# Rotating the heads before normalising them, and new orders for the pieces of three passes

## The chip, the cores and the metric

One core of a Trainium2 chip runs the whole program in one launch. The time is device microseconds of that core. Engines: PE (TensorE), DVE (VectorE), ACT (ScalarE), POOL (GpSimd), SP (SyncE, which issues DMAs).

## What is computed

A decoder of two layers over x of 32 batch items, 112 tokens, width 256, with a context of 375 tokens for each item. Each sublayer reads a layernorm of x and is added to x:

```python
x = x + _L0_attn_ref(_layernorm(x), ...)            # 16 heads of 16, 4 key heads, q and k rms-normed and rotated, causal
x = x + _L0_xattn_ref(_layernorm(x), ctx_1024, ...) # 16 heads of 64, causal, over the first 112 context tokens
x = x + _L0_ffn_ref(_layernorm(x), ...)             # 256 to 1024 to 256, with a low-rank term of one token
x = x + _L1_attn_ref(_layernorm(x), ...)            # 8 heads of 128 over latents of width 32
x = x + _L1_xattn_ref(_layernorm(x), ctx_1024, mask, ...)  # 16 heads of 16 over 375 context tokens
x = x + _L1_ffn_ref(_layernorm(x), ...)             # mixture: 2 of 4 encoder layers for each item

def _rms_norm(x): return x * rsqrt(mean(square(x), axis=-1) + 1e-05)
def _apply_rope(x, cos, sin):
    x1, x2 = x[..., :d], x[..., d:]
    return concatenate([x1 * cos - x2 * sin, x2 * cos + x1 * sin], axis=-1)
```

The norm's factor is one number for each token and head, so it commutes with the rotation. The output is x, as f32. TensorE's operands are f32, but for a few small bf16 ones.

## The kernel before

The program has three passes over the batch. The first computes layer 0's self-attention and cross-attention and stores x in DRAM. The second does layer 0's FFN, layer 1's self-attention and cross-attention and the gate. The third goes through 64 pairs of item and expert, sorted by expert. One item (112 tokens on partitions) is a unit of work.

Each pass has four **lanes** (s = 0 to 3) with buffers and semaphores of their own. A lane takes eight items in the first two passes and sixteen in the third. A **round** is one item of every lane (106.6 us in pass 1, 170.6 in pass 2; 61.8 in pass 3, where it is called a group). The lanes run offset against each other, so that one lane's softmax lies beside another's matmuls. In PSUM each lane has two banks of its own.

On each engine a lane's work on an item is written as a generator, `batch(s, rd)`, cut into **pieces** by `yield`. What runs next on an engine is set by strings of digits: `ORDER["pe1"]` is the order of PE's pieces in the first pass, `"dve2"` of DVE's in the second, and so on for `sp`, `act` and `pool` (from L59). A digit is the lane whose next piece is issued; a 4 is a piece of one-time work beside the lanes (on PE the folding of weights). `run_order` (from L168) walks a string:

```python
    for mark in order:
        s = int(mark)
        ...
        if next(runs[s], "over") == "over":
            runs.pop(s)
```

Each engine runs its instructions strictly in that order. A piece that waits for a semaphore holds back all that is behind it on its engine. The strings repeat the same digits for each steady round.

The names that matter below:

- **Pass 1.** PE: transposes of normed x, of the rotated heads and of ON (L400), q, k and v in one (L410), scores (L463), transposes of the output (L481), projection of the transposed OT (L489), cross-attention (from L406). DVE: layernorm (L665 to L667), KX, a bias added to cross-attention keys (L684), sums of squares by head (L688, L689), **the rope piece** (L690 to L703: QKN holds q and k of 20 heads, SQ is scratch, R shares its buffer with ON), QM, masked queries (L708), the causal mask as a product (L714, PT), division of the output by the sums (L718, L719, ON), maxima (L747) and softmax product (L753, L754). POOL: `inverse_root`, a power of -0.5, one value by token for layernorm or 20 for the heads (L775, rstd). ACT: copies of transposes (OT by L547), exponentials (L570, L591).
- **Pass 2.** PE: transposes (L906), projections (L919), the FFN (L927, L931, L946, L948), transposes of the context (L957), layer 1's self-attention (L1017, L1028, transposes of probabilities L1035), layer 1's cross-attention: scores in eight pieces (L1068) whose maxima DVE takes (L1328), maxima transposed (L1072), scores computed again the other way round (L1083, L1089), output (L1098, L1105), gate (L1116). DVE: softmax product of self-attention (L1302, L1303). ACT: exponentials (L1182, L1202), OT copies (POT, L1209, L1210).
- **Pass 3.** PE: transposes of x (L1558), q, k and first FFN matrix (L1564), v (L1582), scores (L1598), transposes of probabilities (L1611), o (L1619), its projection (L1626), second FFN matrix (L1642). DVE: start of an item (L1780) with its masked queries BQM (L1783), residual (L1801), layernorm (L1760 to L1762) and normalising (L1766 to L1770), maxima (L1791) and product (L1796). ACT: exponentials (L1677). When the expert changes, its weights come by DMA (Bwexp, Brexp).

Of the kernel before, what the change touches and what calls it, by code (L numbers as in the profile page):

```python
# [9 lines left out]
ALU = mybir.AluOpType  # L10
# [3 lines left out]
B, T, D = 32, 112, 256  # L14
LC, KT3, KP = 375, 3, 125
C2 = D // 128
H = 16
# [23 lines left out]
def offsets(parts):  # L41
    at, out = 0, {}
    for name, w in parts:
# [16 lines left out]
    "pool2": ("332200113201230122233323010011021301222333230100110213012223332301001102130122233323010011021301"  # L60
            "2223332301001102130122233323010011021301222333230100110213012301"),
    "dve2": ("332233220011332232001123230012123233230231230231203123230201310101010101010101201232223332233322"
            "013010001113230011232300212313232302312302312031232302013101010101010101012012322233322333220130"
            "100011132300112323002123132323023123023120312323020131010101010101010120123222333223332201301000"
            "111323001123230021231323230231230231203123230201310101010101010101201232223332233322013010001113"
            "230011232300212313232302312302312031232302013101010101010101012012322233322333220130100011132300"
            "112323002123132323023123023120312323020131010101010101010120123222333223332201301000111323001123"
            "230021231323230231230231203123230201310101010101010101201232223332233322013010001113230011232300"
            "2123132323023123023120312323020131010101010101010120123233010101"),
    "sp2": ("230132012233230011012233230011012233230011012233230011012233230011012233230011012223330001112301"),  # L70
    "pe2": ("332233220333132222323233223202312300110011201023123023201300131123023123010123230230123012312003"
            "123101230123012301230123012301232013220101320123012301201322301220123013013301330123232233200113"
            "023123001100201023131213012023130023110231230101232302301230123120031231012301230123012301230123"
            "012320132201013201230123012013223012201230130133013301232322332001130231230011002010231312130120"
# [118 lines left out]
def build(nc, x, ctx, mask, wa, ca, ra, up, we, re_, gb, kc, kb, rtc, out, xmid, lg, mrow, sel, nb=B):  # L193
    with ExitStack() as es:
# [49 lines left out]
        with ExitStack() as phase:  # L244
# [361 lines left out]
            def _(dve):  # L606
# [48 lines left out]
                def batch(s, rd):  # L655
# [1294 lines left out]
```

## Time and profile before

| | |
|---|---|
| median of three runs | 3372.88 us (3371.21 to 3380.98) |
| profiled execution | 3381.32 us |
| its span | 3379.8 us |
| mean granted clock | 0.946 |
| PE busy | 3066.6 us, 91% |
| first pass | from 21 to 909 us |
| second pass | 914 to 2307 us |
| third pass | 2321 to 3369 us |

The profile is of one execution. Its span leaves 1.5 us of the execution's own time outside. PE's busy time includes stretches in which the clock granted to it is at half. A wait is listed with the engine and line that ended it. Of three executions in the table's first row, the profiled one is nearest the longest.

### The profile page before, as it was taken

To read this page: it belongs to the slowest core of one execution; us is meant where nothing else is said; L and a number is where in the kernel's file an instruction comes from. 1 tells how busy PE (TensorE), PEld (TensorE's weight loads), DVE (VectorE), ACT (ScalarE), POOL (GpSimd) and SP (SyncE) were. 2 spreads that over 40 slices of the span, in tenths; PEclk is the share of its full clock that TensorE was granted. 3 is DMA by queue.
4 is the path that set the end of the run, shared out by engine and by line. 5 is a ranking of instruction groups with operands and counts; after the bars stand their busy time and mean duration, and the time that the engine had idled before them with its cause. 6 is when DMAs were issued, how large, how long until landed. Compare 5 with 4: busy or idle time off the path is not lost. (4 is left out here: it accounts for less than half of the span.)

```text
span 3379.8 us, 81462 instructions
## 1 busy us (share of the span) xinstructions
PE 3066.6 (91%) x31387; PEld 2439.9 (72%) x31387; DVE 2044.4 (60%) x6892; ACT 1934.5 (57%) x6463; POOL 397.0 (12%) x457
## 2 busy tenths in 40 slices
PE   7999999999797979797989897975999989899998
PEld 5777777777575757575757575754888878788886
DVE  3676666666546464646464646453677766767775
ACT  2665566656444545454545454543677767677775
POOL 2111211122000000000000000100111111111111
PEclk9999999999898989898989898986999999999999
DMA  3000000000110101010101010005111022020100
GB/s 117 16 16 15 12 12 16 15 16 17 43 40 9 32 9 33 9 32 9 32 9 32 9 32 9 9 7 194 19 18 18 16 61 59 17 62 14 18 16 9
DMA packets 63706, 95.69 MB, mean 28 GB/s; under 512 B 6962, under 2 KB 58754, under 8 KB 61778
## 3 DMA queue, kind: packets, MB, share of 16 engines
q1 hardware_dynamic: 54946, 82.74, 7.7%
q0 software_dynamic: 8368, 7.70, 1.9%
q8 instruction: 248, 4.06, 0.5%
q14 instruction: 144, 1.18, 0.1%
HBM read 72.04 MB, written 18.37 MB: 27 GB/s over the span
## 5 line engine op out<-in xcount | busy, mean ns | idle before, releaser
L1564 PE MATMUL bps<-BXT,Bwexp 128*128 128x112 f32 x3072 | 378.6, 280 | 4.7 <-ACT BXT L1694 2.6
L1564 PEld LDWEIGHTS bps<-BXT,Bwexp 128*128 128x128 f32 x3072 | 365.4, 196 | 17.9 <-ACT BXT L1694 6.0
L1677 ACT ACTIVATE BPT<-bps,Blow 112x112 f32<-112x112 f32 x1024 | 350.4, 438 | 12.1 <-DVE Blow L1792 12.1
L1328 DVE CUSTOM_DVE_ANT_0 PON<-pps,PMR 112x375 f32<-112x375 f32 x512 | 252.2, 546 | 139.1 <-PE pps L1068 138.1
L1202 ACT ACTIVATE PPT<-pps,mcol 125x896 f32<-125x896 f32 x192 | 183.8, 1004 | 189.6 <-PE pps L1089 189.5
L1677 ACT ACTIVATION_READ_ACCUMULATOR BPT<-bps,Blow 112x1 f32 x1024 | 275.4, 292 | 0.0
L1642 PE MATMUL bps<-Bwexp,BPT 128*112 128x256 f32 x1024 | 237.7, 380 | 0.0
L775 POOL TENSOR_TENSOR rstd<-var,nhalf 112x1 f32<-112x1 f32 (+1 forms) x96 | 154.7, 1614 | 705.6 <-DVE var L667 536.3
L1363 POOL TENSOR_TENSOR Prstd<-Pvar,nhalf 112x1 f32<-112x1 f32 x128 | 72.7, 568 | 1237.8 <-DVE Pvar L1232 1237.0
L591 ACT ACTIVATE PT<-PT,low 112x112 f32<-112x112 f32 x512 | 190.8, 376 | 25.5 <-DVE low L750 25.0
L1642 PEld LDWEIGHTS bps<-Bwexp,BPT 128*112 128x112 f32 x1024 | 173.7, 176 | 39.5 <-ACT BPT L1701 2.6
L1068 PE MATMUL pps<-PKT,PQM 32*112 32x375 f32 x1024 | 132.1, 587 | 64.5 <-DVE Pmx L1328 55.8
L1701 ACT ACTIVATE BPT<-bps,Bwexp 128x112 f32<-128x112 f32 x512 | 138.5, 426 | 67.0 <-PE bps L1564 67.0
L1841 POOL TENSOR_TENSOR Brstd<-Bvar,nhalf 112x1 f32<-112x1 f32 x128 | 87.3, 682 | 716.6 <-DVE Bvar L1762 716.6
L1240 DVE TENSOR_TENSOR PX<-PX,pps 112x256 f32<-112x256 f32 x96 | 40.0, 417 | 177.1 <-PE pps L977 93.4
L1791 DVE TENSOR_REDUCE Bmx<-bps 112x8 f32<-112x896 f32 x128 | 138.7, 1084 | 6.6 <-PE bps L1598 6.5
L1796 DVE TENSOR_TENSOR BPT<-BPT,Brec 112x896 f32<-112x896 f32 x128 | 139.8, 1092 | 4.4
L747 DVE CUSTOM_DVE_ANT_0 PT<-ps,constb 112x112 f32<-112x112 f32 x512 | 104.5, 270 | 61.8 <-PE ps L509 61.7
L1611 PE MATMUL bps<-const,BPT 112*112 112x112 f32 x1024 | 119.4, 266 | 22.8 <-ACT BPT L1677 18.9
L406 PEld LDWEIGHTS ps<-CT,wa_sb 128*128 128x128 f32 x1024 | 124.9, 196 | 12.9 <-issue 5.5
L1611 PEld LDWEIGHTS bps<-const,BPT 112*112 112x112 f32 x1024 | 104.6, 137 | 41.0 <-issue 31.0
L927 PE MATMUL pps<-PXT,Pwa_sb 128*128 128x112 f32 x1024 | 128.6, 279 | 5.7 <-ACT PCT L1150 5.7
(307 smaller groups left out, 7063.0 us busy)
## 6 DMA issues: line engine op xcount, KB each, us to landing
Bwexp<-in_we SPq DMA_DIRECT2D x7, 2311.0 KB, 22.2
PCX<-in_ctx SPq DMA_DIRECT2D x24, 375.0 KB
out<-BY POOLq DMA_DIRECT2D x64, 112.0 KB, 3.0
BXIN<-xmid SPq DMA_DIRECT2D x61, 112.0 KB, 2.0
Bwexp<-in_we SPq DMA_DIRECT2D x7, 770.0 KB, 4.6
Brexp<-in_re SPq DMA_DIRECT2D x7, 672.0 KB, 9.5
XIN<-in_x SPq DMA_DIRECT2D x32, 112.0 KB
CX<-in_ctx SPq DMA_DIRECT2D x32, 112.0 KB
```

Source lines behind the costliest of these rows:

```text
L591: m = A(PT[s][:, h, :], PT[s][:, h, :], ACT.Exp, bias=low[s][:, h:h + 1], accum_out=sums[s][:, h:h + 1])
L775: g.tensor_tensor(rstd[s][:, 0:n], var[s][:, 0:n], nhalf[0:T, 0:n], ALU.pow).then_inc(rstd_ready[s], 1)
L1068: m = mm(bank[k][i][0:T, 0:LC], QM[k][g, c, v, :], KT[k][g, c, :], start=True, stop=True)
L1202: A(PT[s][0:KP, k, :, :].rearrange("p (i v) q -> p i (v q)", i=2), PS[s][0:KP, :, 0:QW], ACT.Exp, bias=mcol[:, k, bass.ds(rd + s * quarter ...
L1328: m = v.tensor_tensor_reduce(out=ON[s][0:T, i * LC:(i + 1) * LC], in0=bank[s][i][0:T, 0:LC], in1=MR[s][:, :], scale=1.0, scalar=-3.0e38, o ...
L1564: m = mm(o[:, j * T:(j + 1) * T], wt[:, c, n0 + j * 128:n0 + (j + 1) * 128], rhs[:, c, :], start=(c == 0), stop=(c == 1))
L1611: m = transpose(bank[s][i][0:T, v * T:(v + 1) * T], PT[s][0:T, 8 * c + 4 * i + v, :], ident[0:T, 0:T])
L1642: m = mm(b0[0:T, 0:D], HT[s][:, mt, :], W(s, "l2", FT)[:, mt, :], start=(mt == 0), stop=(mt == FT - 1))
L1677: m = A(PT[s][0:T, h, :], bank[s][i][0:T, v * T:(v + 1) * T], ACT.Exp, scale=0.25, bias=low[s][:, h:h + 1], accum_out=sums[s][:, h:h + 1])
L1701: m = A(HT[s][:, mt, :], bank[s][g][:, j * T:(j + 1) * T], ACT.Relu, bias=wc(s, "b1")[:, mt:mt + 1])
L1791: chained(v.tensor_reduce(mx[s][:, eight], PS[s][0:T, :, 0:QW].rearrange("p i (v k) -> p i v k", v=4), AX_X, ALU.max))
L1796: v.tensor_tensor(PT[s][0:T, eight, :], PT[s][0:T, eight, :], rec[s][:, eight].unsqueeze(2).to_broadcast((T, 8, T)), ALU.mult).then_inc(so ...
```

## The change

Two things. First, in pass 1, DVE's rope piece: the heads are rotated as they are, before the norm's factor is known; the factor is multiplied in last, and the wait for it stands just before that. The piece has six operations before and after.

```diff
                     t.wait(sq_ready[s])
-                    t.wait(rstd_ready[s])
                     q3 = QKN[s][:, :].rearrange("p (h d) -> p h d", h=20)
-                    chained(v.tensor_tensor(q3, q3, rstd[s][:, 0:20].unsqueeze(2).to_broadcast((T, 20, 16)), ALU.mult))
-
                     t3 = SQ[s][:, :].rearrange("p (h d) -> p h d", h=20)
                     v.tensor_tensor(t3[:, :, 0:8], q3[:, :, 8:16], sin[:, 0:8].unsqueeze(1).to_broadcast((T, 20, 8)), ALU.mult)
                     chained(v.tensor_tensor(t3[:, :, 8:16], q3[:, :, 0:8], sin[:, 8:16].unsqueeze(1).to_broadcast((T, 20, 8)), ALU.mult))
                     chained(v.tensor_tensor(q3, q3, cos.unsqueeze(1).to_broadcast((T, 20, 16)), ALU.mult))
-                    v.tensor_tensor(R[s][:, 0:D], QKN[s][:, 0:D], SQ[s][:, 0:D], ALU.add)
+                    chained(v.tensor_tensor(q3, q3, t3, ALU.add))
+                    t.wait(rstd_ready[s])
+                    v.tensor_tensor(R[s][:, 0:D].rearrange("p (h d) -> p h d", h=H), q3[:, 0:H, :],
+                                    rstd[s][:, 0:H].unsqueeze(2).to_broadcast((T, H, 16)), ALU.mult)
                     v.tensor_tensor(R[s][:, D:2 * D].rearrange("p (g r d) -> p g r d", g=4, r=4),
                                     q3[:, 16:20, :].unsqueeze(2).to_broadcast((T, 4, 4, 16)),
-                                    t3[:, 16:20, :].unsqueeze(2).to_broadcast((T, 4, 4, 16)), ALU.add).then_inc(rope_ready[s], 1)
+                                    rstd[s][:, 16:20].unsqueeze(2).unsqueeze(3).to_broadcast((T, 4, 4, 16)), ALU.mult).then_inc(rope_ready[s], 1)
```

Second, all strings of `ORDER` but `pool3` have new digits, of the same length and with each lane's digits as often as before. Two lines of one of them:

```diff
     "pe2": (
...
-            "231300231102312301012323023012301231200312310123012301230123012301230123201322010132012301230120"
...
+            "013213123102312301012323023012301231200312310123012301230123012301230123201322010132320123201230"
```

Three places of the new orders follow. A digit behind a name is the lane.

DVE in a steady round of pass 1, from the place right behind the sums of squares of lane 1 (the rope piece of lane 1 and the ON of lanes 2 and 3). Before:

```order
L714 TENSOR_TENSOR PT3<-PT3,const 112x896 x2
L708 TENSOR_TENSOR QT0<-ps0,hm2 128x224 x2
L694 TENSOR_TENSOR QKN1<-QKN1,rstd1 112x320
L697 TENSOR_TENSOR SQ1<-QKN1,const 112x20x8
L698 TENSOR_TENSOR SQ1<-QKN1,const 112x20x8
L699 TENSOR_TENSOR QKN1<-QKN1,const 112x320
L700 TENSOR_TENSOR ON1<-QKN1,SQ1 112x256
L701 TENSOR_TENSOR ON1<-QKN1,SQ1 112x256
L718 RECIPROCAL rec2<-ps2 112x16
L719 TENSOR_TENSOR ON2<-ps2,rec2 112x256
L718 RECIPROCAL rec3<-ps3 112x16
L719 TENSOR_TENSOR ON3<-ps3,rec3 112x256
```

and with the change, where the rope piece begins with the rows of SQ1 from QKN1 and const, and ends with those that read rstd1:

```order
L714 TENSOR_TENSOR PT2<-PT2,const 112x896 x2
L708 TENSOR_TENSOR QT0<-ps0,hm2 128x224 x2
L718 RECIPROCAL rec3<-ps3 112x16
L719 TENSOR_TENSOR ON3<-ps3,rec3 112x256
L694 TENSOR_TENSOR SQ1<-QKN1,const 112x20x8
L695 TENSOR_TENSOR SQ1<-QKN1,const 112x20x8
L696 TENSOR_TENSOR QKN1<-QKN1,const 112x320
L697 TENSOR_TENSOR QKN1<-QKN1,SQ1 112x320
L699 TENSOR_TENSOR ON1<-QKN1,rstd1 112x256
L701 TENSOR_TENSOR ON1<-QKN1,rstd1 112x256
L718 RECIPROCAL rec2<-ps2 112x16
L719 TENSOR_TENSOR ON2<-ps2,rec2 112x256
```

The division for lane 3 has moved from behind the rope piece to ahead of it, and the operations that read rstd1 are its last two. In the other three lanes the rope piece now stands directly behind the sums of squares.

PE in pass 2, at the end of a steady round, from the transposes of the last output of layer 1's cross-attention (PON) of lane 2 on. Before:

```order
L906 MATMUL pps<-const,PON 128x112 x2
L1116 MATMUL pps<-const,PXO 128x1 x2
L1083 MATMUL pps<-PMXT,msel 125x112 x16
L1089 MATMUL pps<-PQM,PKT 125x224 x8
L906 MATMUL pps<-const,PXN 128x112 x2
L919 MATMUL pps<-Pwz_sb,POT 112x256 x2
L1083 MATMUL pps<-PMXT,msel 125x112 x16
L1089 MATMUL pps<-PQM,PKT 125x224 x8
L946 MATMUL pps<-PXT 96x112 x2
L948 MATMUL pps<-PXN,const 32x64 x4
```

and with the change:

```order
L906 MATMUL pps<-const,PON 128x112 x2
L1116 MATMUL pps<-const,PXO 128x1 x2
L919 MATMUL pps<-Pwz_sb,POT 112x256 x2
L906 MATMUL pps<-const,PXN 128x112 x2
L1083 MATMUL pps<-PMXT,msel 125x112 x16
L1089 MATMUL pps<-PQM,PKT 125x224 x8
L946 MATMUL pps<-PXT 96x112 x2
L948 MATMUL pps<-PXN,const 32x64 x4
L1116 MATMUL pps<-const,PXO 128x1 x2
L927 MATMUL pps<-PXT,Pwa_sb 128x112 x8
```

The projection L919 (lane 3's) and the transposes of PXN (lane 2's, the start of its FFN) stood behind the first scores L1083 and L1089 after the gate product L1116; they now stand ahead of them.

PE in pass 3, in the middle of a group. Before:

```order
L1558 MATMUL bps<-const,BXIN 128x112 x2
L1582 MATMUL bps<-Bwexp,BXT 112x256 x2
L1564 MATMUL bps<-BXT,Bwexp 128x112 x8
L1626 MATMUL bps<-Bwexp,BKT 112x256 x2
L1582 MATMUL bps<-Bwexp,BXT 112x256 x2
L1611 MATMUL bps<-const,BPT 112x112 x8
L1598 MATMUL bps<-BKT,BQM 112x112 x16
L1558 MATMUL bps<-const,BPT 128x112 x2
L1619 MATMUL bps<-BPT,BV 32x112 x16
```

and with the change:

```order
L1582 MATMUL bps<-Bwexp,BXT 112x256 x2
L1558 MATMUL bps<-const,BXIN 128x112 x2
L1626 MATMUL bps<-Bwexp,BKT 112x256 x2
L1564 MATMUL bps<-BXT,Bwexp 128x112 x8
L1611 MATMUL bps<-const,BPT 112x112 x8
L1582 MATMUL bps<-Bwexp,BXT 112x256 x2
L1558 MATMUL bps<-const,BPT 128x112 x2
L1619 MATMUL bps<-BPT,BV 32x112 x16
L1598 MATMUL bps<-BKT,BQM 112x112 x16
```

The scores L1598 (lane 0's) stood ahead of the transposes of BPT (lane 3's) and of o, L1619 (lane 2's); they now stand behind both, and the projections L1582 and L1626 and the transposes L1558 ahead of them have changed places. On DVE the normalising of lane 3 (L1766 to L1770), which stood behind the start of lane 0's item with its BQM, stands ahead of it now.

## Rows read from the trace of the kernel before

**Rows 1.** The page: its head, busy time by engine, granted clock in 40 slices.
```profile
span 3379.8 us, 81462 instructions
...
PE 3066.6 (91%) x31387; PEld 2439.9 (72%) x31387; DVE 2044.4 (60%) x6892; ACT 1934.5 (57%) x6463; POOL 397.0 (12%) x457
...
PEclk9999999999898989898989898986999999999999
```

**Rows 2.** Windows: span, PE, PEld, DVE, ACT, POOL busy, clock, DMA share, GB/s.
```profile
21.20:143.20 122.00, 108.13 (x952) 86.92 (x953) 72.97 (x266) 60.78 (x188) 20.87 (x14) 0.94 0.09 33
249.80:356.40 106.60, 104.30 (x962) 81.76 (x961) 71.67 (x269) 65.72 (x204) 19.34 (x13) 1.00 0.05 15
...
1263.00:1433.60 170.60, 152.66 (x1704) 113.25 (x1700) 90.10 (x368) 82.66 (x204) 12.71 (x20) 0.92 0.07 21
...
2508.50:2570.30 61.80, 59.64 (x627) 52.14 (x626) 45.80 (x109) 46.95 (x202) 8.82 (x12) 1.00 0.10 17
```

**Rows 3.** PE's waits, second pass, 1263 to 1433.6: total us, times, longest.
```profile
PE pps L1068 <- DVE Pmx L1328: 7.0, 6, 2.8
PE pps L1035 <- DVE PPT L1303: 2.6, 2, 2.5
PE pps L1083 <- ACT PPT L1202: 2.3, 3, 1.1
```

**Rows 4.** PE's waits, first pass, 249.8 to 356.4.
```profile
PE ps L400 <- DVE ON L719: 1.0, 2, 0.7
PE ps L489 <- ACT OT L547: 0.5, 1, 0.5
PE ps L463 <- ACT PT L570: 0.4, 1, 0.4
```

**Rows 5.** PE's waits, third pass, 2508.5 to 2570.3.
```profile
PE bps L1611 <- ACT BPT L1677: 1.3, 2, 1.0
PE bps L1598 <- DVE BQM L1783: 0.9, 1, 0.9
```

**Rows 6.** DVE's timeline, first pass: start us, us, operation [idle before it].
```profile
249.84 1.09 DVE L754 TENSOR_TENSOR PT<-PT,rec 112x896 f32<-112x896 f32 x1
...
296.57 0.49 DVE L694 TENSOR_TENSOR QKN<-QKN,rstd 112x320 f32<-112x320 f32 x1 [1.47 <-POOL rstd L775]
```

**Rows 7.** POOL's timeline, first pass.
```profile
248.90 4.06 POOL L775 TENSOR_TENSOR rstd<-var,nhalf 112x20 f32<-112x20 f32 x2 [10.90 <-DVE var L689]
...
268.12 3.54 POOL L775 TENSOR_TENSOR rstd<-var,nhalf 112x20 f32<-112x20 f32 x1 [2.57 <-DVE var L689]
...
292.15 4.31 POOL L775 TENSOR_TENSOR rstd<-var,nhalf 112x20 f32<-112x20 f32 x1 [5.74 <-DVE var L689]
```

**Rows 8.** DVE's timeline, second pass.
```profile
1364.45 1.09 DVE L1303 TENSOR_TENSOR PPT<-PPT,Prec 112x896 f32<-112x896 f32 x1
```

**Rows 9.** PE's timeline, second pass, end of a round.
```profile
1419.31 0.68 PE L1083 MATMUL pps<-PMXT,msel 32*125 32x112 bf16 x16 [1.13 <-ACT PPT L1202]
```

**Rows 10.** Windows, columns as in rows 2: stretches of the second pass.
```profile
1360.70:1370.90 10.20, 6.91 (x43) 3.92 (x44) 8.67 (x40) 5.89 (x28) 0.00 (x0) 0.50 0.01 2
1381.20:1391.40 10.20, 8.73 (x83) 6.18 (x83) 4.28 (x15) 2.68 (x5) 0.00 (x0) 0.50 0.01 2
1418.70:1425.50 6.80, 6.19 (x66) 4.64 (x70) 2.44 (x11) 3.17 (x7) 1.28 (x3) 0.50 0.15 38
```

**Rows 11.** PE's timeline, second pass: one place of two successive rounds, and their ends.
```profile
1017.71 0.90 PE L1068 MATMUL pps<-PKT,PQM 32*112 32x375 f32 x8 [1.00 <-DVE Pmx L1328]
...
1092.57 0.41 PE L906 MATMUL pps<-const,PXN 112*128 112x112 f32 x2
...
1187.43 0.90 PE L1068 MATMUL pps<-PKT,PQM 32*112 32x375 f32 x8 [1.00 <-DVE Pmx L1328]
...
1263.00 0.41 PE L906 MATMUL pps<-const,PXN 112*128 112x112 f32 x2
```

**Rows 12.** DVE's timeline, third pass.
```profile
2554.26 0.80 DVE L1783 SCALAR_TENSOR_TENSOR BQM<-bps,Bwexp,hm 128x224 f32<-128x224 f32 x2
```

More of the change, by code:

```diff
@@ new lines @@
+    "dve1": ("323132142333222324103001132210003120332230301320123210021310030210123333101333220223122200100200"
+            "011113311220312133223030132012321002131003021012333310133322022312220010020001111331122031213322"
+            "303013201232100213100302101233331013332202231222001002000111133112203121332230301320123210021310"
+            "030210123333101333220223122200100200011113311220312133223030132012321002131003021012333310133322"
+            "022312220010020001111331122031213322303013201232100213100302101233331013332202231222001002000111"
+            "133112203121332230301320123210021310030210123333101333220223122200100200011113311220312133223030"
+            "1320123210021310030210123101021011"),
@@ new lines @@
+    "sp1": ("320132013332220001113201333222000111320133322200011132013332220001113201333222000111320133322200"
+            "01113201333322220000111133220011"),
+    "act3": ("321032103210321032312301320120130332223332221103210032312313100203213302213210310310202121032100"
+            "323123131002032133022132103103102021210321003231231310020321330221321031031020212103210032312313"
+            "100203213302213210310310202121032100323123131002032133022132103103102021210321003231231310020321"
+            "330221321031031020212103210032312313100203213302213210310310202121032100323123131002032133022132"
+            "103103102021210321003231231310020321330221321031031020212103210032312313100203213302213210310310"
+            "202121032100323123131002032133022132103103102021210321003231231310020321330221321031031020212103"
+            "210032312313100203213302213210310310202121032100323123131002032133022132103103212020131201302301"
+            "23131002032133022120101010110100"),
@@ new lines @@
+    "dve3": ("321032103231201302103332223332120112003232321312010330310122203130132021121000323232131201033031"
+            "012220313013202112100032323213120103303101222031301320211210003232321312010330310122203130132021"
+            "121000323232131201033031012220313013202112100032323213120103303101222031301320211210003232321312"
+            "010330310122203130132021121000323232131201033031012220313013202112100032323213120103303101222031"
+            "301320211210003232321312010330310122203130132021121000323232131201033031012220313013202112100032"
+            "323213120103303101222031301320211210003232321312010330310122203130132021121000323232131201033031"
+            "0122203130132022113012300232131210033031012220313012021011001100"),
```

150 lines of the change are left out of this document (63 added, 87 removed).

## Prediction

> **What bounds the kernel now.** I read the page first: the span is 3379.8 us, PE is busy 3066.6 us of it (91%), DVE 60%, ACT 57% [rows 1]. The slices of the granted clock show 9, but swing between 9 and 8 in the second pass (and 6 once, at its end). So TensorE is the bound, and there are three ways to gain: to fill a gap in front of a matmul, to raise the clock, or to do less. The change does none of the last: it leaves the work as it is.
>
> Next the view by windows, one steady round of each pass [rows 2]. A first-pass round takes 106.6 us with PE busy 104.30, so 2.3 us are idle; the clock is 1.00. A second-pass round takes 170.6 us with PE busy 152.66 at a mean clock of 0.92: 17.9 us idle. A third-pass group (four items) takes 61.8 us with 2.2 idle, clock 1.00. The first round of the first pass takes 122.0 us with 13.9 idle. There are seven steady rounds in pass 1, eight rounds in pass 2 and sixteen groups in pass 3. The chance for pass 2 is the largest, but most of its idle time belongs to DVE: of PE's waits, 7.0 us are for the row maxima of L1328, and 2.6 us (once 2.5) for the softmax product of L1303 [rows 3].
>
> Then PE's waits in the same rounds, which say what the new orders can fill: 1.0 us before the transposes of ON (twice), 0.5 before the projection of OT and 0.4 before L463 in pass 1 [rows 4]; 2.3 us before L1083, for the exponential of L1202, in pass 2 [rows 3]; 0.9 us before the scores L1598, for the masked queries BQM, and 1.3 before L1611 in pass 3 [rows 5].
>
> **Pass 1: the rotation and the orders.** The rope piece had six operations and has six. One 320-wide product by the factor (0.49 us, L694) goes, one 320-wide sum comes; the last two change a sum into a product of the same output size. I cost the work at nothing. What moves is the wait: before, DVE stood 1.47 us for POOL in front of L694 and then needed 2.4 us to the end of the piece, which begins at 296.57 [rows 6]; now four operations (about 1.5 us) run ahead of the wait and two (0.85 us) behind it. The rotated heads come 1.5 us sooner after POOL's result. POOL's power takes 3.54 us alone [rows 7], so where the rope stands right behind the sums of squares, as in the new order for three lanes, DVE still waits some 2 us in the middle of it; behind it queue the residual, the layernorm and the maxima. Followed through the new order, none of these is late for PE, since DVE is busy only 71.7 of 106.6 us. The order also puts ON of lane 3 ahead of lane 1's rope; it was behind it. So PE's 1.0 us for ON goes, and of the 0.5 and 0.4 behind it I take a little: **-1.1 us a round**, bounds 0 (the new stall takes as much) and -2.3 (all idle time), seven rounds: **-8**. In the first round the fold's pieces are spread anew among those of the lanes; of 13.9 idle I take **-2**, bounds 0 and -4.
>
> Can the rotation run beside POOL's power at all? The product L754, with two SBUF inputs, ran for 1.09 us from 249.84 [rows 6], inside the 3.54 us of the power that began at 248.90 (the first of the two in that row); the same shape took 1.09 us in L1303 with POOL idle [rows 8]. So DVE was not held. But the power that began at 292.15, beside mask products of DVE already running, took 4.31 us, 0.8 more than alone [rows 7]. I go by L754, and keep the other as a rival. The Trainium skill ("SBUF — State Buffer", section "Who interferes with whom") speaks against this part: a DVE instruction with two SBUF inputs and a GpSimd instruction that reads SBUF share a port, and whichever is there first shuts the other out wholly until it is done. By that rule pass 1 would give some 6 us less than my term; the trace contradicts it at L754 and fits it at 292.15.
>
> **Pass 2: the gap.** The DVE-bound score stage keeps its order but for one exchange (the reciprocal and product of lane 0 before a maximum), worth some tenths, in front of which PE waits 2.5 us [rows 3]. At the end of the round, lane 3's projection and lane 2's transposes now stand before the next scores L1083. PE's wait of 1.13 us for L1202 [rows 9] gets work in it: with a tenth or two elsewhere **-1.25 us a round**, bounds 0 and -2.3 (all waits for L1202 before L1083 [rows 3]).
>
> **Pass 2: the clock.** Three stretches a round run at a granted 0.50 (1.2 instead of 2.4 GHz): 10.2, 10.2 and 6.8 us [rows 10]. The first lies in the score stage, where DVE is busy 8.7 of 10.2 us, so PE's rate matters little. The third lies in dense work: PE busy 6.19 of 6.8. At full rate that work would take half: 3.1 us. It begins at 1418.7, within the gap before L1083 [rows 9], after a score stage in which PE had waited again and again. With the gap filled and the stage behind it reordered the stretch may go. How a small gain fares is shown by one round: lane 1's maxima came 169.72 us after the last time (1187.43 against 1017.71) and the end of the round 170.43 after it (1263.00 against 1092.57) [rows 11]. Against the usual 170.6 the round was 0.9 early and ended only 0.2 early: the slow stretches took back over three quarters. So of the two gains together (3.1 + 1.25) I take back 1.0, most of the gap's part, and have **-3.4 us a round**; seven rounds, since the last has no successor to overlap: **-24**. Bounds: 0 (all taken back), and -9 a round (the second slow stretch, PE busy 8.73, goes too: 4.4 more).
>
> **Pass 3.** Lane 3's second projection, lane 3's transposes and lane 2's o are now ahead of the scores L1598 of lane 0, and DVE's normalisation of lane 3 is ahead of lane 0's masked queries. In the old order BQM is written from 2554.26 for 0.80 us [rows 12] and PE waits 0.9 for it [rows 5]. PE now has about 1.5 us of work moved ahead of them, and DVE delays BQM by 0.4 us: the gap fills, **-0.9 us a group**. The 1.0 us of L1611 for L1677 stays [rows 5]. Eleven of the groups are regular, the others are those of weight changes and both ends: **-10**, bounds 0 and -24 (1.5 by 16).
>
> **Sum:** -8 -2 -24 -10 = -44. Against the profiled execution (3381.3) that is 3337; that execution was as long as the longest of the three runs shown, so I set the sum against their median, 3372.9: **3329 us**.
>
> **The rivals.**
> - **The second pass's round is held.** A gain of 1 to 2 us is taken back whole by the slow stretches, as most of it was above [rows 11], and the third stretch stays. Then -20 remain: **3353**. For it: the pull back is in the trace. Against: the gap filled lies at the very start of the third stretch.
> - **Other side: a slow stretch more.** The new order sets sparse work where it was dense, and the clock falls once more each round. A stretch like the second (8.73 us busy in 10.2) costs 4.4 to 5.1 us; seven times 5.1 is +36, less 20 elsewhere and with nothing of the gap: **3389**. It decides once the second pass's round grows by over 2.9 us (20 divided by 7). For it: a round has three stretches already at PE busy 152.66 of 170.6. Against: the stage where PE is emptiest keeps its order, and the rest stays packed.
> - **The rotation waits for POOL.** The two engines can't work beside each other, as the late power at 292.15 suggests [rows 7]. Then the rotation runs only after the power, the rotated heads come 2.4 us behind it as before, and only the new place of lane 3's ON is left: -0.35 a round (the smaller of the two waits for ON [rows 4]), -2.5 in seven instead of -8: **3335**. Against: L754 [rows 6]. It is the rule of the Trainium skill named above.
> - **The change gives nothing.** Each gap filled opens one behind it: ACT's exponentials in pass 3, OT in pass 1, and the second pass held: within 10 us of **3373**.
>
> **How the numbers follow.** Forecast 0.50, round held 0.27, rotation blocked 0.08, nothing gained 0.06, slow stretch more 0.09. Faster by over 0.3% (10 us; about what a measurement of this kernel tells from none) is the sum of the first three, 0.85; within 0.3% 0.06; slower 0.09. The range reaches up to the held round with 7 us on it, 3360; down to two slow stretches gone in most rounds (-63 in place of -24 gives 3290, of which I take two thirds): 3303. What lies below takes about 0.05, and above about 0.15.
>
> **What would show each step.** Pass 1: a steady round of 105.5 us, no wait of PE for L719 above 0.3, DVE's wait for POOL now in the middle of the rope, and the rotation's operations at 0.33 and 0.49 us beside the power. Pass 2: a round of 167.3 us with the third slow stretch gone and no wait before L1083 at the end of the round; 170.7 with three stretches means the held round, over 173.5 the other side. Pass 3: groups of 60.9 us with no wait for L1783. The forecast is wrong if the second pass's rounds move by anything but 2.5 to 4.5 us down, or if pass 1 and pass 3 together give under 10 us.

## The result and the profile after

| | before | changed |
|---|---|---|
| median of six runs | 3373.95 us | 3359.19 us |
| lowest to highest | 3371.21 to 3381.29 | 3355.98 to 3361.95 |
| ratio, 95% interval | | 0.9954, 0.994 to 0.9967 |
| profiled execution | 3381.32 | 3361.95 |
| first pass ends | 908.9 | 909.1 |
| second pass, from its first matmul to its last gate product (L1116) | 1392.3 | 1372.3 |
| third pass, from its first matmul to its last | 1047.4 | 1047.7 |

The change is faster by 14.8 us, 0.46% (interval 0.33 to 0.6%), where I had forecast 44 us. The page of the changed kernel (busy time by engine, granted clock in 40 slices) looks like the page before [rows 1]:

```profile
span 3360.4 us, 81448 instructions
...
PE 3060.4 (91%) x31387; PEld 2439.9 (73%) x31387; DVE 2038.8 (61%) x6892; ACT 1907.9 (57%) x6449; POOL 387.0 (12%) x457
...
PEclk8999999999898999898989898986999999999999
```

The two profiled executions differ by 19.4 us, and all of it lies in the second pass. The first pass ends where it did, and the third takes as long as it did. The windows of one steady round of the first pass, two successive ones of the second and one of the third (columns as in [rows 2]):

```profile
237.00:343.10 106.10, 103.45 (x961) 81.83 (x960) 70.88 (x269) 64.75 (x204) 19.35 (x12) 1.00 0.05 15
1405.00:1572.50 167.50, 151.78 (x1702) 112.18 (x1701) 90.31 (x369) 79.90 (x202) 12.52 (x20) 0.93 0.07 21
1572.50:1742.90 170.40, 154.68 (x1702) 114.61 (x1701) 90.23 (x369) 80.01 (x202) 12.51 (x20) 0.91 0.07 21
2491.00:2552.60 61.60, 59.72 (x627) 52.34 (x626) 45.77 (x109) 46.90 (x202) 8.10 (x12) 1.00 0.10 17
```

The first pass's round is 106.1 instead of 106.6 us, but PE is idle 2.65 us in it (106.10 less 103.45), more than the 2.30 before: what fell is its busy time, by 0.85 us for the same matmuls, and no run here says why. In the second pass the round shown first is 167.5 with 15.7 us idle instead of 17.9. The next is 170.4 with the same 15.7 idle: its third slow stretch lasts 10.2 us instead of 3.4. Of the seven rounds of the pass three take 167.3 to 167.5, three 165.3, 166.6 and 168.1, and one 170.4. The third pass's group is 61.6 with 1.9 idle instead of 2.2. PE's waits in the rounds of pass 1, pass 2 and pass 3, in that order, answer to [rows 4], [rows 3] and [rows 5]:

```profile
PE ps L400 <- DVE XN L671: 1.3, 1, 1.3
PE ps L463 <- ACT PT L570: 0.6, 1, 0.6
PE ps L463 <- DVE QT L708: 0.5, 1, 0.5
```

```profile
PE pps L1068 <- DVE Pmx L1328: 7.2, 7, 2.8
...
PE pps L919 <- ACT POT L1210: 1.3, 2, 0.7
PE pps L1035 <- DVE PPT L1303: 1.3, 1, 1.3
PE pps L1083 <- ACT PPT L1202: 1.1, 2, 1.0
```

```profile
PE bps L1611 <- ACT BPT L1677: 1.3, 2, 1.0
PE bps L1642 <- ACT BPT L1701: 0.6, 1, 0.6
```

The waits that my terms rested on are gone or smaller, and each pass has a new or a longer one. In pass 1 both waits for ON went, and one of 1.3 us for XN came. In pass 2 the wait for L1303 fell from 2.6 to 1.3 and that for L1202 from 2.3 to 1.1, one of 0.8 us before L927 is gone, and that for POT grew from 0.7 to 1.3. In pass 3 the 0.9 us for BQM went and 0.6 for L1701 came.

At the end of a round of pass 2, where [rows 9] has 1.13 us before L1083, PE's timeline and the window of the third slow stretch are now:

```profile
1409.28 2.05 PE L919 MATMUL pps<-Pwz_sb,POT 128*112 128x256 f32 x4 [0.63 <-ACT POT L1210]
```

```profile
1409.30:1412.70 3.40, 3.40 (x30) 2.54 (x34) 2.30 (x11) 1.25 (x3) 0.92 (x2) 0.50 0.29 67
```

The wait before L1083 is gone, and 0.63 us stand before L919 in its place. The slow stretch begins there and lasts 3.4 instead of 6.8 us [rows 10].

**The new wait of pass 1** is at one place. PE's timeline, then DVE's:

```profile
322.52 0.41 PE L400 MATMUL ps<-const,ON 112*128 112x112 f32 x2
324.26 0.41 PE L400 MATMUL ps<-const,XN 112*128 112x112 f32 x2 [1.34 <-DVE XN L671]
```

```profile
321.51 0.43 DVE L719 TENSOR_TENSOR ON<-ps,rec 112x256 f32<-112x256 f32 x1
321.85 0.41 DVE L725 TENSOR_TENSOR X<-XIN,ps 112x256 f32<-112x256 f32 x1
...
323.80 0.41 DVE L671 TENSOR_SCALAR XN<-X,mv,rstd 112x256 f32<-112x256 f32 x1 [0.66 <-POOL rstd L775]
```

The new order has ON of lane 1 ahead of the residual and layernorm of lane 0 (L725, from 321.85) where the old one had them the other way round. The transposes of ON find it ready, and the transposes of XN behind them wait 1.34 us. Before, this place had 0.65 for ON and 0.47 for OT:

```profile
322.51 0.41 PE L400 MATMUL ps<-const,ON 112*128 112x112 f32 x2 [0.65 <-DVE ON L719]
...
323.85 1.12 PE L489 MATMUL ps<-wa_sb,OT 128*112 128x256 f32 x4 [0.47 <-ACT OT L547]
```

**The rotation beside POOL's power.** DVE's timeline of one rope piece, from the sums of squares on, then POOL's:

```profile
250.09 0.17 DVE L689 TENSOR_SCALAR var<-var 112x20 f32<-112x20 f32 x1
250.18 0.32 DVE L694 TENSOR_TENSOR SQ<-QKN,const 112x160 f32<-112x160 f32 x1
250.41 0.35 DVE L695 TENSOR_TENSOR SQ<-QKN,const 112x160 f32<-112x160 f32 x1
250.79 0.49 DVE L696 TENSOR_TENSOR QKN<-QKN,const 112x320 f32<-112x320 f32 x1
251.32 0.49 DVE L697 TENSOR_TENSOR QKN<-QKN,SQ 112x320 f32<-112x320 f32 x1
254.00 0.42 DVE L699 TENSOR_TENSOR ON<-QKN,rstd 112x256 f32<-112x256 f32 x1 [2.18 <-POOL rstd L775]
```

```profile
250.34 3.55 POOL L775 TENSOR_TENSOR rstd<-var,nhalf 112x20 f32<-112x20 f32 x1 [10.90 <-DVE var L689]
...
295.18 4.32 POOL L775 TENSOR_TENSOR rstd<-var,nhalf 112x20 f32<-112x20 f32 x1 [8.31 <-DVE var L689]
```

The four operations of the rotation run beside the power (250.34 to 253.89; the first begins just before it) in 0.32, 0.35, 0.49 and 0.49 us, what such operations took in the old order behind the power, and the power takes 3.55. Then DVE stands 2.18 us, three times a round. The power that begins during the mask product L714 again takes 4.32. The product had begun at 295.01 and takes 1.09 us, so 0.92 of it were left, and the power is 0.77 longer than alone; all eight such powers of the pass are. Those that begin with 0.2 us or less left of L694 lose nothing, and one in e3 that begins with 0.46 us left of L696 takes 3.86, 0.32 more. So a power begun beside a two-input operation of DVE is longer by somewhat less than what was left of that operation, as if it waited for it. DVE's operations that begin inside a power are not held.

### The profile page after: what moved, and what is told of

It is laid out like the page before. It is cut to its first block and busy times, and to the rows that moved or that the text cites. A ratio compares the mean times of both kernels' runs of the same rounds, so it can differ in the third digit from the quotient of the medians.

```text
span 3360.4 us, 81448 instructions
## 1 busy us (share of the span) xinstructions
PE 3060.4 (91%) x31387; PEld 2439.9 (73%) x31387; DVE 2038.8 (61%) x6892; ACT 1907.9 (57%) x6449; POOL 387.0 (12%) x457
## 5 line engine op out<-in xcount | busy, mean ns | idle before, releaser
L1202 ACT ACTIVATE PPT<-pps,mcol 125x896 f32<-125x896 f32 x192 | 186.3, 1006 | 182.7 <-PE pps L1089 182.7
L1642 PE MATMUL bps<-Bwexp,BPT 128*112 128x256 f32 x1024 | 239.3, 382 | 8.8 <-ACT BPT L1701 8.8
L1642 PEld LDWEIGHTS bps<-Bwexp,BPT 128*112 128x112 f32 x1024 | 174.5, 177 | 51.8 <-ACT BPT L1701 14.8
L1701 ACT ACTIVATE BPT<-bps,Bwexp 128x112 f32<-128x112 f32 x512 | 138.2, 424 | 70.2 <-PE bps L1564 70.2
L1841 POOL TENSOR_TENSOR Brstd<-Bvar,nhalf 112x1 f32<-112x1 f32 x128 | 75.8, 593 | 722.0 <-DVE Bvar L1762 722.0
L406 PE MATMUL ps<-CT,wa_sb 128*128 128x112 f32 x1024 | 130.8, 282 | 0.0
L927 PE MATMUL pps<-PXT,Pwa_sb 128*128 128x112 f32 x1024 | 129.8, 281 | 0.0
```

Source lines behind the costliest of these rows:

```text
L406: m = mm(bk[:, j * T:(j + 1) * T], wt[:, c, m2 * 128:(m2 + 1) * 128], rhs[:, c, :], start=(c == 0), stop=(c == C2 - 1))
L1202: A(PT[s][0:KP, k, :, :].rearrange("p (i v) q -> p i (v q)", i=2), PS[s][0:KP, :, 0:QW], ACT.Exp, bias=mcol[:, k, bass.ds(rd + s * quarter ...
L1642: m = mm(b0[0:T, 0:D], HT[s][:, mt, :], W(s, "l2", FT)[:, mt, :], start=(mt == 0), stop=(mt == FT - 1))
L1701: m = A(HT[s][:, mt, :], bank[s][g][:, j * T:(j + 1) * T], ACT.Relu, bias=wc(s, "b1")[:, mt:mt + 1])
```

## The experiments

All kernels below are edits of the kernel before or of the changed one. The ratio is to the kernel before, run on the same chip beside each; a saving or loss in us is the median against the median of those runs (3377.7 to 3378.5). By the intervals a ratio is known to 3 to 8 us.

**One pass at a time.** Each of these takes the strings of one pass from the change and leaves the others.

```diff
 e1_pass2_only: ORDER of the kernel before
-pe2 act2 dve2 pool2 sp2 (old)
+pe2 act2 dve2 pool2 sp2 (of the change)
 e2_pass1_only: the new rope piece, and
-pe1 act1 dve1 pool1 sp1 (old)
+pe1 act1 dve1 pool1 sp1 (of the change)
 e3_rope_only: the new rope piece, ORDER as before
 e4_pass3_only: ORDER of the kernel before
-pe3 act3 dve3 sp3 (old)
+pe3 act3 dve3 sp3 (of the change)
```

> The kernel before with the second pass's new orders alone. Theory S (the whole gain of the change is the second pass's; the other two passes give back at one place what they win at another): 15 to 20 us under the kernel before, as the full change. Rival D (each pass gives some of it, and the profiled execution only hid what passes 1 and 3 bring): -8 or less in magnitude here. Steady rounds of the second pass 167.4 us against 170.6, with the third slow stretch 3.4 instead of 6.8 us.

> The kernel before with the new rotation and the new orders of the first pass alone. Theory S: no change beyond 3 us either way, since seven steady rounds of 106.1 instead of 106.6 win 3.6 us and new stretches at half clock in the first and the last round cost as much. Rival F (my forecast of that pass was right on its terms, and something else ate it in the full change): -8 to -10. Rival D: -4 or more.

> The kernel before with the new rotation, all orders as they were. In the old order of DVE the rope piece stands behind more work, so that its wait for POOL was 1.5 us or less in the steady round. Theory S: the new rotation brings the heads 1.5 us sooner at one or two lanes and PE's two waits for ON shrink by 0.3 to 0.7 in a round: -2 to -5 us in all. Rival N: PE's waits are not set by the rope piece: within 1 us of the kernel before.

> The kernel before with the third pass's new orders alone. Theory S: within 2 us of the kernel before, as groups of 61.56 instead of 61.75 us win 2 us and the first groups lose 2. Rival F (the 0.9 us of each group are won): -10.

| kernel | median | ratio, interval | us |
|---|---|---|---|
| e1, pass 2's orders | 3358.30 | 0.9934, 0.9916 to 0.9952 | -19.4 |
| e2, rotation and pass 1's orders | 3379.05 | 1.0004, 0.9991 to 1.0017 | +1.3 |
| e3, rotation alone | 3369.22 | 0.9972, 0.996 to 0.9984 | -8.5 |
| e4, pass 3's orders | 3379.43 | 1.0002, 0.9991 to 1.0013 | +1.7 |

Theory S holds: the second pass is the whole gain (e1, e2 and e4 sum to -16.4, the full change has -14.8). In e1's profile five of the seven rounds take 167.3 us with a third slow stretch of 3.4, as expected. What I had not thought of is e3. The rotation alone, in the old orders, gives 8.5 us, more than either theory asked, and the new orders of the first pass take it back: e2 is 10 us slower than e3. DVE's one wait for POOL in a rope piece in a round of e3, and the longest of four in a round of the kernel before:

```profile
271.73 0.42 DVE L699 TENSOR_TENSOR ON<-QKN,rstd 112x256 f32<-112x256 f32 x1 [1.61 <-POOL rstd L775]
```

```profile
271.77 0.49 DVE L694 TENSOR_TENSOR QKN<-QKN,rstd 112x320 f32<-112x320 f32 x1 [3.13 <-POOL rstd L775]
```

The four waits of the kernel before are 0.54, 3.13, 1.21 and 1.47 us, 6.4 in all, so 4.7 us of DVE's waiting went. Of PE's waits in the round only one went by it, 0.35 us for the ON behind lane 1's rope piece. The windows of a round of e3 and of two successive rounds of e2, and a slice of 1.7 us of the second of those:

```profile
250.00:356.00 106.00, 104.06 (x963) 81.77 (x962) 71.52 (x269) 65.66 (x204) 19.28 (x13) 1.00 0.05 15
```

```profile
234.80:340.90 106.10, 103.45 (x962) 81.83 (x961) 70.87 (x269) 64.69 (x204) 19.33 (x12) 1.00 0.05 15
340.90:448.60 107.70, 105.12 (x962) 83.38 (x961) 70.91 (x269) 64.69 (x204) 19.33 (x12) 0.98 0.05 14
...
430.70:432.40 1.70, 1.70 (x13) 1.50 (x11) 1.52 (x15) 0.00 (x0) 0.55 (x1) 0.50 0.17 39
```

The six rounds of e3 between the first and the last take 106.0. Of the same six in e2 two take 106.1 and four 107.4 to 107.7, since TensorE's clock falls to half for some 3.4 us in them. It falls just behind the new wait, here:

```profile
428.09 0.41 PE L400 MATMUL ps<-const,XN 112*128 112x112 f32 x2 [1.34 <-DVE XN L671]
...
431.10 1.74 PE L516 MATMUL ps<-const,PT 112*112 112x112 f32 x8
```

The transposes L516 take 1.74 us there against 0.96 to 0.98 at full clock. Four such rounds are 6 of the 10 us. The wait alone doesn't fix how many there are: the full change has the same first pass, and one such round of six. The ten profiles with the old rope piece and the old first orders have none, one or two each (the kernel before one), the four with the new rotation in the old orders one between them.

**The rotation and its orders.** e5_new_orders_old_rope is the full change with the rope piece of the kernel before; e7_gap_split alters the place of the 1.34 us.

```diff
 e7, pe1
-Ot.1  transposes L516 of lane 3  projection L489 of lane 0
+Ot.1  projection L489 of lane 0  transposes L516 of lane 3
 e7, dve1
-ON of lane 1 (L718, L719)  residual and layernorm of lane 0 (L725)
+residual and layernorm of lane 0 (L725)  ON of lane 1 (L718, L719)
```

> The full change without the new rotation: new orders in all three passes, the rope piece as before. Theory R (the rotation itself is worth 8 us wherever it stands, since the heads come 1.5 us sooner): about 8 us slower than the full change, 3367. Rival G (the new orders of the first pass put the rope where its end matters to PE's wait for XN or not at all): within 3 us of the full change, since there the largest wait is for the layernorm behind ON of lane 1, half a round away. Rival P (in the new orders three rope pieces stand right behind the sums of squares and hold DVE for the whole power): more than 15 us slower than the full change.

> The full change with one place of the first pass altered: the projection of lane 0's OT ahead of lane 3's transposes on PE, and lane 0's layernorm ahead of lane 1's ON on DVE, as in the old order. PE's one wait of 1.34 us for XN should become two of about 0.5. Theory C (the one long gap makes the clock fall for 3.4 us in some rounds, each 1.5 us): the rounds of 107.5 vanish, steady rounds 105.8 to 106.1, 3 to 6 us under the full change. Rival W (only the wait counts): 0.3 us a round, -2, and rounds of 107.5 as often as before.

e5 came out at 3404.61, ratio 1.0084 (1.006 to 1.0107): 26 us slower than the kernel before and some 41 slower than the full change. That is theory P. DVE's timeline and PE's waits in 111.8 us of one of its rounds (they take 111.8 to 113.6 us, the longer ones with a slow stretch):

```profile
262.99 0.49 DVE L694 TENSOR_TENSOR QKN<-QKN,rstd 112x320 f32<-112x320 f32 x1 [3.72 <-POOL rstd L775]
```

```profile
PE ps L400 <- DVE XN L671: 3.9, 3, 1.3
PE ps L400 <- DVE ON L701: 1.3, 1, 1.3
```

With the wait for POOL at the head of the piece, DVE stands 3.72 us three times a round, and PE waits for what is queued behind. So the rotation and the new orders of this pass belong together: in them the rotation is worth nearly 6 us a round, in the old ones 0.6. Together they are still no better than the rotation in the old orders.

e7 came out at 3368.73, ratio 0.9972 (0.9961 to 0.9982), slower than the full change by 5 to 10 us (by the gains, or by the medians). The wait did not split into halves:

```profile
324.51 0.99 PE L522 MATMUL ps<-PT,V 112*64 112x112 f32 x16 [1.01 <-ACT PT L595]
...
327.71 1.12 PE L489 MATMUL ps<-wa_sb,OT 128*112 128x256 f32 x4 [1.58 <-ACT OT L547]
```

Lane 0's projection went ahead, so lane 3's transposes and ACT's copy of them came later, and PE stood 1.01 and 1.58 us. Of the six rounds behind the first, four took 108.4 to 108.5, again with 3.4 us at half clock, and two 106.9. Neither theory got what it asked, since the edit made more idle time and not less. The slow rounds are as many as in e2 and more than in the full change, so this run doesn't settle what makes them.

**The second pass.** One exchange on DVE (e9), the end of the round (e10), both (e11); the exchange undone in the new orders (e13); the end of the round laid out fully (e14), that with the exchange (e15), and the exchange with the new rotation (e16). A digit behind a point is the lane.

```diff
 e9, dve2 (e13 is the reverse, in the new orders)
-maxima L1328, fifth pair, of .2   L1302 L1303 of .0
+L1302 L1303 of .0   maxima L1328, fifth pair, of .2
 e10, pe2
-L1083 L1089, second part, of .0 .1   L906 PXN.2   L919 (POT.3)
+L919 (POT.3)   L906 PXN.2   L1083 L1089, second part, of .0 .1
 e10, act2
-exponential L1202 of .1   copy OTb.3 (L1209, L1210)
+copy OTb.3 (L1209, L1210)   exponential L1202 of .1
 e14, as e10, and behind the second part on pe2
-third part of L1083 L1089   L946 L948 L1116 of .2   L1098 of .0 .1   L927 of .2
+L946 L948 L1116 of .2   L927 of .2   third part of L1083 L1089   L1098 of .0 .1
 e14, act2, digits of one round (e10 has 1031201201301)
-1013201201301
+1031220130101
```

> The kernel before with one exchange in the second pass, on DVE alone: lane 0's reciprocal and product (L1302, L1303) ahead of lane 2's fifth pair of maxima. PE's wait of 2.5 us for L1303 should shrink to about 1.3. Theory Q (the round's length goes in steps of 3.4 us, since a gain only counts once a slow stretch shortens): steady rounds stay at 170.6 and the kernel within 4 us of the one before. Rival L (gains count as they come): rounds of 169.4 to 170.0, -5 to -9.

> The kernel before with the end of the second pass's round alone: lane 3's projection and lane 2's transposes ahead of the second part of the scores on PE, and lane 3's copy OTb between the two exponentials on ACT. PE's wait of 1.13 us before L1083 should go. Theory Q: rounds stay at 170.6, or fall a whole step to 167.3 if this is what shortens the third slow stretch, which begins at this gap. Rival L: rounds of 169.5, -8.

> Both edits of the second pass together, on the kernel before. Theory T (these two are the whole gain of the second pass's new orders): rounds of 167.3 with a third slow stretch of 3.4 us, -19. Rival E (the rest, the dense FFN part laid out anew, is needed too): rounds above 168.5. If each alone gives nothing and both together -19, the step (theory Q) is shown.

> The second pass's new orders alone (as in the run that had -19.4), with the one exchange on DVE undone: lane 2's fifth pair of maxima again ahead of lane 0's product. Theory X (the exchange is most of that pass's gain): 10 to 20 us lost, 3368 to 3378, rounds of 169 to 170.7. Rival N (the new orders win elsewhere, the exchange only wins where the rest is old): 3358 to 3362.

> The kernel before with the end of the second pass's round laid out as in the new order, more fully than in the run that was 25 us slower: behind the second part of the scores also lane 2's gram, gate and first hidden half, ahead of the third part. Theory V (the 25 us came because the work that filled the gap was then missing two places later, where PE waited 2.1 us): that wait falls below 0.5 and the kernel is within 5 us of the one before, or faster by up to 8. Rival K (what costs there is the clock, which falls once more whatever is moved): rounds of 174 and +20 to +25 again.

> The filled tail and the exchange together on the old orders. If these are the whole of the second pass's gain: 3358, rounds of 167.3. If the tail gives nothing: 3364, as the exchange alone. If the clock takes what both win, as it did with the short tail edit: 3370 or more.

> The smallest version: the new rotation and the one exchange on DVE, all other orders old. If they add: -8.5 and -14.7, so 3355, within 5 us of the rotation with all new orders of the second pass (3351.6) and 4 us under the full change. If the exchange owes its gain to how the rounds happened to stand to the clock: 3360 to 3370, or runs that spread by over 10 us.

| kernel | median | ratio, interval | us |
|---|---|---|---|
| e9, exchange | 3363.84 | 0.9964, 0.9947 to 0.998 | -14.7 |
| e10, short tail | 3403.85 | 1.0082, 1.006 to 1.0104 | +25.4 |
| e11, both | 3387.03 | 1.0025, 1.0016 to 1.0035 | +8.5 |
| e13, new orders, exchange undone | 3361.32 | 0.9957, 0.9942 to 0.9971 | -17.1 |
| e14, filled tail | 3377.88 | 0.9996, 0.9986 to 1.0005 | -0.5 |
| e15, filled tail and exchange | 3361.19 | 0.9938, 0.9921 to 0.9954 | -17.2 |
| e16, exchange and new rotation | 3353.40 | 0.992, 0.9903 to 0.9936 | -25.0 |

By the expectations: e9 gives more in the median than theory Q or rival L allowed. e10 is slower, which neither foresaw. e11 is rival E's, with rounds of 169.0 to 172.9 us; -14.7 and +25.4 sum to +10.7, near its +8.5. e13 is rival N's, e14 within 5 us as theory V said, though waits of up to 0.9 us stay. e15 lies between its first two cases, and e16 adds as expected.

The tail, which the forecast rested on, gives nothing. PE's timeline at the end of a round of e10, its window, and a window of e14:

```profile
1768.01 2.05 PE L919 MATMUL pps<-Pwz_sb,POT 128*112 128x256 f32 x4 [0.63 <-ACT POT L1210]
...
1774.17 0.44 PE L1083 MATMUL pps<-PMXT,msel 32*125 32x112 bf16 x16 [2.10 <-ACT PPT L1202]
```

```profile
1612.10:1786.20 174.10, 154.50 (x1705) 115.11 (x1701) 90.17 (x368) 82.94 (x204) 12.68 (x20) 0.91 0.07 20
```

```profile
1604.20:1774.90 170.70, 151.61 (x1705) 112.47 (x1701) 90.09 (x368) 82.68 (x204) 12.67 (x20) 0.93 0.07 21
```

In e10 PE stands 0.63 for POT and then 2.10 us for L1202, where it had 1.13 [rows 9]: the work that fills the first gap was the cover of the next one, and the exponential that stands behind it on ACT comes later too. The third slow stretch is 3.4 us there, a fourth of 6.8 follows, and the round takes 174.1. In e14 the work behind is moved as well; no wait before L1083 is above 0.9 (one of 1.1 stands before L1098), and the third slow stretch falls from 6.8 to 3.4 us, as I had forecast. Still the round takes 170.7. PE is busy 151.6 instead of 152.7 us and idle 19.1 instead of 17.9: what the clock gave was taken up by waiting. The shorter stretch alone doesn't shorten the round.

The exchange, which I had priced at some tenths, gives 14.7 us by itself. Two rounds of e9, with the waits of the first:

```profile
1258.70:1422.80 164.10, 144.98 (x1701) 108.08 (x1702) 90.04 (x368) 82.52 (x205) 12.67 (x20) 0.98 0.07 21
...
1760.30:1927.60 167.30, 148.20 (x1701) 110.56 (x1701) 90.04 (x368) 82.51 (x204) 12.67 (x20) 0.96 0.07 21
```

```profile
PE pps L1068 <- DVE Pmx L1328: 9.2, 8, 2.8
...
PE pps L1035 <- DVE PPT L1303: 1.8, 2, 1.7
```

The wait for L1303 falls by 0.8 and that for the maxima rises by 2.2, so PE is no less idle (19.1 us against 17.9); what fell is its busy time, 144.98 against 152.66, at a clock of 0.98 against 0.92. Of 27.3 us at half clock in a round before, this one has 6.8. It is the shortest of seven, which take 164.1 to 169.2 us and have 6.8 to 23.9 us at half clock, and the profile is of the fastest of five runs (3353.23 to 3369.66), 10.6 us under their median. The exchange wins through the clock, and unevenly; why the slow stretches shorten is not shown. Beside the new rotation (e16) four runs lay within 3.2 us. Undone in the new orders (e13) it costs only 2 us, within the noise, so the rest of those orders brings the same gain another way; the two don't add. With the filled tail (e15) it does as well as all new orders of the pass, and no better than alone within the intervals.

**The third pass.** e8_start_first and e12_act_swap tried to win the group's idle time.

```diff
 e8, dve3 of the kernel before
-residual of .3 (L1801)   start of .0 (L1780, L1783)
+start of .0 (L1780, L1783)   residual of .3 (L1801)
 e12, act3 of the change (new rotation, pass 1 old, passes 2 and 3 new)
-exponentials L1677 of .1   L1701 of .3, twice
+L1701 of .3, twice   exponentials L1677 of .1
```

> The kernel before with one exchange in the third pass, on DVE alone: the start of lane 0's item with its BQM ahead of lane 3's residual. PE's order stays. PE's wait of 0.9 us for BQM goes without anything moved behind it. Theory L (the new order of pass 3 won nothing because it made the scores later, and ACT's exponentials with them, so that 0.6 us came back before L1642): here the scores come earlier, groups of 60.8 to 61.1 us, -9 to -14 in all. Rival M (the loop through ACT sets the group whatever the gap): groups of 61.5 or more, within 3 us of the kernel before.

> New rotation, old orders in the first pass, new ones in the second and third, and in the third one exchange on ACT: lane 3's activations of the first FFN matrix (L1701) ahead of lane 1's exponentials (L1677). Theory A (in the new order of pass 3 the wait of 0.63 us before L1642 is there because the scores came later, and so lane 1's exponentials, with L1701 behind them on ACT): that wait goes; groups of 61.0 us against 61.57 if nothing else is late, -26 -7 = 33 us under the kernel before. Rival B (ACT is what sets the group): the time comes back behind lane 1's exponentials, at L1611 or L1598, and groups are 61.5 or longer.

Both lost: e8 3406.77, ratio 1.0094 (1.007 to 1.0118), groups of mostly 63.4; e12 3417.72, ratio 1.0121 (1.0101 to 1.0142), regular groups of 65.2 to 66.9. DVE's timeline of e8 and PE's waits in a group of e12:

```profile
2617.70 0.42 DVE L1780 TENSOR_TENSOR BX<-BXIN,Brexp 112x256 f32<-112x256 f32 x1 [3.63 <-SPq L1492]
```

```profile
PE bps L1558 <- DVE BPT L1766: 3.2, 1, 3.2
PE bps L1611 <- ACT BPT L1677: 1.3, 2, 1.0
```

In e8 DVE stood 3.63 us for SP's sign that the expert's rows are in place (L1492; here the expert stays and nothing is loaded). In the kernel before this sign comes 0.3 us before the start that needs it. The residual and the normalising were behind it. Neither theory L nor rival M foresaw that. In e12 the wait before L1642 is gone, as theory A said, and 3.2 us for L1766 came instead. Theory A's size is wrong and rival B's place is too. ACT's waits before L1701, in that group and in one of the full change:

```profile
ACT BPT L1701 <- PE bps L1564: 9.1, 4, 4.7
```

```profile
ACT BPT L1701 <- PE bps L1564: 3.6, 2, 2.2
```

ACT stands up to 4.7 us for L1701, with lane 1's exponentials behind it. That the chain from them leads to the late normalising is my reading, not shown by a run.

**All that helps.** e6_rope_and_pass2 has the new rotation and the second pass's new orders; the first and third pass keep the old ones.

```diff
 e6: the change, with
-pe1 act1 dve1 pool1 sp1, pe3 act3 dve3 sp3 (of the change)
+pe1 act1 dve1 pool1 sp1, pe3 act3 dve3 sp3 (of the kernel before)
```

> The kernel before with the new rotation and the second pass's new orders; passes 1 and 3 keep their old orders. If the parts add up: -19.4 for pass 2 (median of its run) and -8.5 for the rotation, so about 28 us under the kernel before, 3350, and some 10 us under the full change. If the two share their gain (the second pass's rounds are held at steps and take up what comes earlier): no better than -20.

3351.63, ratio 0.9922 (0.9898 to 0.9946), -26.7, where -27.9 was expected: the parts add. Its four runs, 3347.16 to 3353.69, all lie under the six of the full change. e16, with two small edits, does the same within the intervals, at 3353.40.

## Why the prediction was wrong

The sign was right and the range held the time, at its edge (3359 in 3303 to 3360); the size was a third of the forecast. One sign of being wrong that the prediction named did appear: passes 1 and 3 together gave nothing, where it asked for 10 us. By its steps:

- **What bounds the kernel** was right: TensorE, with small gaps and the clock.
- **Pass 1, rotation: -8 with the orders.** The step on the rotation held. The 1.47 us that I read for it before is one of four waits of 0.54 to 3.13. DVE waits 2.2 us in the middle of the piece (2 forecast), and the rotation runs beside the power at its own speed. Alone it gave -8.5. Not all of that is PE's waits: 0.6 us in seven rounds are 4, of which 0.35 a round is a wait; in the profiles the rest is one round of 108.1 that isn't there, and a shorter first round of pass 2, both of them the clock's doing and not forecast. So it is luck in part that -8.5 lies so near -8. The rival that the rotation waits for POOL is refuted. The rule of the Trainium skill that the rival named (SBUF — State Buffer, section Who interferes with whom) does not hold DVE back here. It fits POOL, whose power beside a running L714 takes 4.32 instead of 3.55 us.
- **Pass 1, orders.** The step that failed is "followed through the new order, none of these is late for PE". I followed the new place of lane 3's ON, and not that ON of lane 1 had passed lane 0's layernorm. XN is 1.34 us late, and with 0.5 more before L463, for QT, PE's idle time rose by 0.35 us a round, where I had it fall by 1.1. That the round is 0.5 shorter all the same comes from PE's busy time, which I had not forecast. And I let the clock out of this pass, because it stood at 1.00: behind that one gap it falls in some rounds, 1.5 us each. The orders cost 10 us (e2 against e3). The -2 for the first round did not come either.
- **Pass 2, the gap: -1.25 a round.** PE's idle time did fall, by 2.2, but mostly elsewhere: 1.3 before L1035 (the exchange) and 0.8 before L927. At the place forecast 1.13 went before L1083 and 0.63 came back before L919. By itself the work put there opened a gap of 2.1 behind (e10), and with the cover behind it moved too it gave nothing (e14).
- **Pass 2, the clock: -3.4 a round.** The size was right: the round shown is 167.5 against 170.6, seven rounds forecast as 24 and measured as 20 for the pass. The make-up was not. The step that failed is the 3.1 us for a third slow stretch that goes whole: it halved, and PE's busy time fell by 0.9 us (152.66 to 151.78), while idle time gave 2.2. Nor was the reason. A third stretch of 3.4 instead of 6.8 us also stands in e14, with rounds of 170.7. The exchange in the score stage, where I wrote "some tenths" since DVE is the bound there, wins 15 us by itself (7 to 18 by the interval): the price of a wait of 2.5 us was read as idle time alone, and it was worth most through the clock.
- **The rival of the held round** comes nearest in its number (3353). In the runs it is half true. Rounds of the second pass bunch at 170.7, 167.3 and 174.1 us over many rounds, and e14 is held at 170.7; yet the full change left that length, and e9 and e13 have rounds between. What sets them is not settled by these runs. That the slow stretches took the gain back in the round of [rows 11], as I wrote, isn't shown either: it has 27.3 us at half clock, like the later rounds of that kernel.
- **Pass 3: -10.** The 0.9 us before L1598 went as forecast, and 0.2 a group was won. The failed step is "the gap fills, -0.9 us a group": I counted what filled it, and not that the scores, and on ACT all that stands behind their exponentials, came later by what filled it; 0.6 came back before L1642. What 0.2 a group won went at the start of the pass, where the first two groups take 2.1 us longer (143.8 us against 141.7 from the pass's first matmul to the same L1582).

The other side, a slow stretch more in every round, did not come in the change (one round has a longer one), but did in e10, at 25 us. I had priced it at 36 before other gains.

## What to carry to other kernels

Where engines run in a fixed order, the work that fills one gap was covering another. Before counting a filled gap as won, look at what stood behind it and on the engine that it waited for: here a filled gap of 1.1 us opened one of 2.1, and one of 0.9 gave 0.2. Test parts of a new order apart from each other; two of the three orders here were worth nothing or less, and the change without them was 8 us better by the medians than with them. In a kernel that TensorE bounds, price a gap twice, as idle time and as what the clock does behind it, even in a pass whose clock stands at full speed.

## What the hardware showed that I had not expected

- A single wait of 1.34 us in dense matmul work was followed by some 3.4 us at half clock in four of six rounds (e2) and one of six (the full change). With 0.65 and 0.47 at this place the kernel before had one slow round of six, and e3 none. The slow rounds are 1.4 to 1.6 us longer.
- Exchanging two pieces on DVE left PE's idle time about as it was, and raised the mean clock of a round from 0.92 to as much as 0.98. Runs of that kernel spread over 16 us; the kernel before spread over 11 in the runs beside them.
- DVE's two-input operations that began inside POOL's power lost nothing. A power begun while one of them ran took longer by somewhat less than what was left of that operation: 0.77 us with 0.92 left, 0.32 with 0.46 left (one case), nothing with 0.2 left.
